# Third layer's attention: value products for two units at a time, and the next maxima ahead of the copy

### Which function is being tuned?

```python
def _L2_xattn_ref(image_embeds, latents, ln1_g, ln1_b, ln2_g, ln2_b, Wq, Wkv, Wo):
    ...                                  # 16 heads of 64
    x = layer_norm(image_embeds, ln1_g, ln1_b)      # (4, 77, 128)
    l = layer_norm(latents, ln2_g, ln2_b)           # (4, 512, 128)
    q = l @ Wq
    kv_in = jnp.concatenate([x, l], axis=1)
    kv = kv_in @ Wkv
    k, v = jnp.split(kv, 2, axis=-1)
    q, k, v = (to_heads(q), to_heads(k), to_heads(v))
    scale = 1.0 / np.sqrt(np.sqrt(DIM_HEAD))
    w = jnp.einsum('bhqd,bhkd->bhqk', q * scale, k * scale)
    w = jax.nn.softmax(w.astype(jnp.float32), axis=-1).astype(q.dtype)
    out = jnp.einsum('bhqk,bhkd->bhqd', w, v)
    out = out.transpose(0, 2, 1, 3).reshape(B, S_lat, INNER)
    return out @ Wo
```

### Which lines change?

The value products are made for two units (a duo) with 128 columns each, all five chunks together, after the transposes of every even unit. The split of the five chunks between VectorE's bank and ScalarE's bank goes from 2 and 3 to 3 and 2, ScalarE's two copies become one, and VectorE takes the maximum of unit u + 2 ahead of the copy for unit u. The sums of a pair of heads are taken two units earlier.

```diff
@@ -1546,11 +1546,11 @@
     H, D = 16, 64
     HP = H // 2
     CH = NT + 1
-    SPLIT = 2
+    SPLIT = 3
     PU = 2 * NT
     U = 2 * PU
-    QUADS = U // 4
-    PQ = PU // 4
+    DUOS = U // 2
+    PD = PU // 2
     TURNS = HP // 2
     BU = U * TURNS
     GROUPS = 2 * HP + 2 + 2 * CH
@@ -1570,7 +1570,7 @@
         qT = k.places["early_experts"][:].rearrange("p (h n) -> p h n", h=HP)
         k_stack, values = sb("k_stack", [P, H, EVEN_KEYS], F32R), sb("values", [P, CH, H * D])
         q_high, q_low = sb("q_high", [P, 2, 2, SEQ], F32R), sb("q_low", [P, 2, 2, SEQ], F32R)
-        probsT = sb("probsT", [P, 2, 2, CH, 2 * P])
+        probsT = sb("probsT", [P, 2, 2, CH, P])
 
         place, at = k.places["product_keys"], 2 * KEYS
         probs = place[:, 0:at].rearrange("p (a n) -> p a n", a=2)
@@ -1591,9 +1591,7 @@
             return ps[:, u % 2 * 2:u % 2 * 2 + 2, :].rearrange("p j n -> p (j n)")[:, keys]
 
         def turned_place(u):
-
-            i, j = u // 2 % 2, u % 2
-            return probsT[:, u // 4 % 2, j, :, i * P:(i + 1) * P]
+            return probsT[:, u // 2 % 2, u % 2, :, :]
 
         def act_takes(g):
 
@@ -1654,7 +1652,7 @@
 
                 pool.sem_inc(projected, GROUPS)
                 pool.sem_inc(scored, U)
-                pool.sem_inc(summed, QUADS)
+                pool.sem_inc(summed, DUOS)
                 with pool.Fori(0, B) as b:
                     hold(pool, projected, b * GROUPS + GROUPS)
                     nc.gpsimd.tensor_copy(inT[:, 0:SEQ], XNT[:, bass.ds(b * SEQ, SEQ)])
@@ -1678,7 +1676,7 @@
 
                     def place_values(hp):
 
-                        hold(pool, summed, (b * HP + hp) * PQ + PQ)
+                        hold(pool, summed, (b * HP + hp) * PD + PD)
                         hold(pool, q_placed, (b * HP + max(hp, 1) + 1) * PARTS)
                         nc.gpsimd.tensor_copy(v_place[:, hp % 2], values[:, :, hp * P:(hp + 1) * P]).then_inc(v_placed, 1)
 
@@ -1767,25 +1765,23 @@
                             if c == SPLIT - 1 or c == CH - 1:
                                 ins.then_inc(turned, 1)
 
-                    def sums(turn, quad, chunks):
-                        pair, i = quad // PQ, quad % PQ
-                        n = b * BU + turn * U + quad * 4 + 3
-                        if 0 in chunks:
-                            hold(pe, dve_took, 1 + n + 1)
-                            hold(pe, act_took, 1 + n + 1)
-                            if i == 0:
-
-                                hold(pe, v_placed, b * HP + turn * 2 + pair + 1)
-                                hold(pe, taken, b * HP + turn * 2 + pair + 1)
-                        for c in chunks:
+                    def sums(turn, duo):
+                        pair, i = duo // PD, duo % PD
+                        n = b * BU + turn * U + duo * 2 + 1
+                        hold(pe, dve_took, 1 + n + 1)
+                        hold(pe, act_took, 1 + n + 1)
+                        if i == 0:
+
+                            hold(pe, v_placed, b * HP + turn * 2 + pair + 1)
+                            hold(pe, taken, b * HP + turn * 2 + pair + 1)
+                        for c in range(CH):
                             n = P if c < NT else CTX
                             for j in range(2):
-                                ins = nc.tensor.matmul(ps[j * D:(j + 1) * D, 6, i * 2 * P:(i + 1) * 2 * P],
+                                ins = nc.tensor.matmul(ps[j * D:(j + 1) * D, 6, i * P:(i + 1) * P],
                                                        v_place[0:n, pair, c, j * D:(j + 1) * D],
-                                                       probsT[0:n, quad % 2, j, c, :], start=(c == 0),
+                                                       probsT[0:n, duo % 2, j, c, :], start=(c == 0),
                                                        stop=(c == CH - 1), tile_position=(0, j * D))
-                        if CH - 1 in chunks:
-                            ins.then_inc(summed, 1)
+                        ins.then_inc(summed, 1)
 
                     def turn_inverse(turn, pair):
                         hold(pe, widened, b * HP + turn * 2 + pair + 1)
@@ -1803,22 +1799,21 @@
                     scores(0, 1)
                     hold(pe, act_copied, b * ACT_OUT + ACT_OUT)
                     hold(pe, dve_copied, b * DVE_OUT + DVE_OUT)
-                    SUMMED = ((0, 1), (2,), (3,), (4,))
 
                     def body(turn, first, last):
                         for u in range(U):
                             ahead(scores, turn, u + 2, last)
                             turn_probs(turn, u)
-                            if u >= 4:
-                                sums(turn, u // 4 - 1, SUMMED[u % 4])
-                            elif not first:
-                                sums(turn - 1, QUADS - 1, SUMMED[u % 4])
+                            if u >= 2 and u % 2 == 0:
+                                sums(turn, u // 2 - 1)
+                            elif u == 0 and not first:
+                                sums(turn - 1, DUOS - 1)
                             if u == PU + 3:
                                 turn_inverse(turn, 0)
                             elif u == 3 and not first:
                                 turn_inverse(turn - 1, 1)
                         if last:
-                            sums(turn, QUADS - 1, range(CH))
+                            sums(turn, DUOS - 1)
                             turn_inverse(turn, 1)
 
                     turns(pe, body)
@@ -1872,13 +1867,13 @@
                     def copy_last(turn, u):
                         hold(act, turned, 4 + 2 * (b * BU + turn * U + u + 1))
 
-                        hold(act, summed, QUADS - 1 + b * (BU // 4) + turn * QUADS + u // 4)
+                        hold(act, summed, DUOS - 1 + b * (BU // 2) + turn * DUOS + u // 2)
                         out = turned_place(u)
-                        nc.scalar.copy(out[:, SPLIT:NT, :], ps[:, 5, 0:(NT - SPLIT) * P].rearrange("p (c n) -> p c n", n=P))
-                        nc.scalar.copy(out[0:CTX, NT, :], ps[0:CTX, 5, (NT - SPLIT) * P:(CH - SPLIT) * P]).then_inc(act_took, 1)
+                        nc.scalar.copy(out[:, SPLIT:CH, :],
+                                       ps[:, 5, 0:(CH - SPLIT) * P].rearrange("p (c n) -> p c n", n=P)).then_inc(act_took, 1)
 
                     def take_sums(turn, pair):
-                        hold(act, summed, QUADS + b * (BU // 4) + turn * QUADS + (pair + 1) * PQ)
+                        hold(act, summed, DUOS + b * (BU // 2) + turn * DUOS + (pair + 1) * PD)
                         out = heads_outT[:, bass.ds(turn * 2 + pair, 1), :].rearrange("p o n -> p (o n)")
                         nc.scalar.copy(out, ps[:, 6, :]).then_inc(taken, 1)
 
@@ -1888,9 +1883,9 @@
                         for u in range(U):
                             ahead(exponentials, turn, u + 1, last)
                             copy_last(turn, u)
-                            if u == PU + 3:
+                            if u == PU + 1:
                                 take_sums(turn, 0)
-                            elif u == 3 and not first:
+                            elif u == 1 and not first:
                                 take_sums(turn - 1, 1)
 
 
@@ -1936,7 +1931,7 @@
                     def copy_first(turn, u):
                         hold(dve, turned, 4 + 2 * (b * BU + turn * U + u) + 1)
 
-                        hold(dve, summed, QUADS - 1 + b * (BU // 4) + turn * QUADS + u // 4)
+                        hold(dve, summed, DUOS - 1 + b * (BU // 2) + turn * DUOS + u // 2)
                         nc.vector.tensor_copy(turned_place(u)[:, 0:SPLIT, :],
                                               ps[:, 4, 0:SPLIT * P].rearrange("p (c n) -> p c n", n=P)).then_inc(dve_took, 1)
 
@@ -1955,8 +1950,8 @@
 
                     def body(turn, first, last):
                         for u in range(U):
+                            ahead(row_max, turn, u + 2, last)
                             copy_first(turn, u)
-                            ahead(row_max, turn, u + 2, last)
                             if u % PU == PU - 1:
                                 invert(turn, u // PU)
                             if u == PU + 4:
```

### Where does the old version spend its time?

How to read it: one execution, slowest core, us unless ns; L and a number is a source line. 1 busy time by engine, 2 the same in 40 slices (tenths; PEclk the granted TensorE clock), 3 DMA queues, 4 the chain that set the end, 5 groups by cost and what they waited for, 6 DMA issues and landing times. The chain is left out here.

```text
span 2166.6 us, 43325 instructions
## 1 busy us (share of the span) xinstructions
PE 1844.3 (85%) x13052; PEld 1269.1 (59%) x13052; DVE 1263.8 (58%) x2891; ACT 1154.5 (53%) x2497; POOL 632.8 (29%) x552
## 2 busy tenths in 40 slices
PE   5689899789797887999999999999689699997452
PEld 4557556678787783665666566566455433334452
DVE  5633477348787856555554654655588677774221
ACT  4123355156554646785785785777257256664121
POOL 2000010147765743332232331332111311110333
PEclk9879899699999998999999999999799789999597
DMA  2200000000000000000000000000200000000101
GB/s 93 109 1 0 0 1 1 1 1 1 1 1 1 1 1 1 2 1 2 2 1 3 1 1 2 2 1 1 106 1 1 1 1 1 2 1 1 48 13 55
DMA packets 18757, 25.03 MB, mean 12 GB/s; under 512 B 1995, under 2 KB 15759, under 8 KB 17807
## 3 DMA queue, kind: packets, MB, share of 16 engines
q1 hardware_dynamic: 17551, 20.65, 2.8%
q0 software_dynamic: 1024, 2.10, 0.3%
HBM read 17.64 MB, written 5.11 MB: 10 GB/s over the span
## 5 line engine op out<-in xcount | busy, mean ns | idle before, releaser
L1350 POOL TENSOR_TENSOR l1f_sums<-l1f_sim 128x2048 f32<-128x2048 f32 x64 | 238.3, 3734 | 136.3 <-DVE l1f_chosen L1497 120.5
L1383 PE MATMUL ps<-l1f_diagonal,l1f_chosen 128*128 128x128 f32 x2048 | 239.9, 278 | 23.7 <-DVE l1f_chosen L1497 15.3
L1383 PEld LDWEIGHTS ps<-l1f_diagonal,l1f_chosen 128*128 128x128 f32 x2048 | 236.1, 194 | 33.1 <-DVE l1f_chosen L1497 17.5
L1940 DVE COPY l2x_probsT<-ps 128x256 f32<-128x256 f32 x256 | 108.7, 425 | 238.0 <-PE ps L1766 237.4
L1869 ACT ACTIVATE product_keys<-ps,l2x_neg_max 128x589 f32<-128x589 f32 x256 | 193.1, 754 | 64.0 <-DVE l2x_neg_max L1934 59.4
L1934 DVE TENSOR_REDUCE l2x_neg_max<-ps 128x1 f32<-128x589 f32 x256 | 194.6, 761 | 11.3 <-PE ps L1751 11.3
L2491 DVE TENSOR_REDUCE l3f_neg_max<-ps 128x2 f32<-128x1024 f32 x128 | 156.4, 1226 | 67.1 <-PE ps L2373 66.8
L1676 POOL TENSOR_TENSOR l2x_q_low<-early_experts,l2x_q_high 64x512 fp32r<-64x512 f32 x128 | 162.4, 1268 | 107.0 <-ACT l2x_q_high L1843 92.6
L1783 PE MATMUL ps<-l2x_probsT,product_keys 128*64 128x256 f32 (+1 forms) x1280 | 192.0, 398 | 1.0 <-ACT l2x_probsT L1878 1.0
L1766 PE MATMUL ps<-ident,product_keys 128*128 128x128 f32 (+1 forms) x1280 | 190.0, 278 | 1.3 <-ACT product_keys L1869 1.3
L1497 DVE SCALAR_TENSOR_TENSOR l1f_chosen<-l1f_sums,l1f_top,ps 128x1024 f32<-128x1024 f32 x128 | 157.6, 1273 | 34.8 <-ACT ps L1444 34.0
(11 more groups left out here) (432 smaller groups left out, 3481.8 us busy)
## 6 DMA issues: line engine op xcount, KB each, us to landing
early_experts<-in_l0f_w SPq DMA_DIRECT2D x2, 1024.0 KB
early_experts<-in_l3f_w SPq DMA_DIRECT2D x1, 2048.0 KB, 7.7
product_keys<-in_l3f_w SPq DMA_DIRECT2D x1, 2048.0 KB, 12.8
sorted_rows<-zeros SPq DMA_DIRECT2D x1, 1472.0 KB, 16.7
l3m_rows<-sorted_rows SPq DMA_DIRECT2D x4, 320.0 KB, 4.4
product_keys<-in_l1f_wq SPq DMA_DIRECT2D x1, 1024.0 KB, 7.1
product_keys<-in_l1f_wqT SPq DMA_DIRECT2D x1, 1024.0 KB, 9.1
sorted_y<-l3m_y SPq DMA_DIRECT2D x2, 512.0 KB, 3.2
```

The source lines that it names most:

```text
L1350: nc.gpsimd.tensor_tensor(sums[:, n % SUM_SLOTS].rearrange("p h (i j) -> p h i j", i=K), sim[:, t % 2, h:h + 2, :].unsqueeze(3).broadcast_ ...
L1383: ins = nc.tensor.matmul(TURNED[:, c * P:(c + 1) * P], chosen[:, n % CHOSEN_SLOTS, h % 2, c * P:(c + 1) * P], diagonal[:, t % 2, h, :], st ...
```

### How long did it take before?

| | us |
|---|---|
| median of 3 runs | 2169.49 (2166.07 to 2170.95) |
| the profiled execution's own time | 2168.51 |
| its span | 2166.6 |
| TensorE matmul busy, whole span | 1844.3 |
| VectorE busy | 1263.8 |
| ScalarE busy | 1154.5 |
| TensorE busy in 1210 to 1360 us (third batch of the changed loop) | 144.91 of 150.00 |
| VectorE busy in the same stretch | 77.05 |
| ScalarE busy in the same stretch | 104.32 |

### What was predicted before the run?

The prediction took TensorE to bound the attention loop. From 2169.5 us it took off 33 and 4 and added 38, giving 2170.5, then said 2172 us since half-wide products may be less efficient; range 2145 to 2202.

### Did it help?

The edit hardly moved the run time (+0.33%).

The changed kernel took 2175.99 us (median of 10 runs, 2170.08 to 2181.92) against 2169.26 us before on the same chip: a ratio of 1.0033, 95% interval 1.0021 to 1.0045. It is a little slower, by some 7 us, outside the noise but far less than either of the two large terms that the change moves.

The account below looks back on a forecast made before the run.

Parts of the forecast that it names:

- two large terms: In the attention loop, 33 us gained by grouped value products and 38 us given back waiting for VectorE's copy.
- TensorE is the bound in the loop, and a group of five half-wide chunks costs 1.24 us: In the attention loop TensorE runs without a pause; five half-wide chunks at 0.22 us plus 0.14 make 1.24 us.
- The route to slower that was feared most: In the value products, weight loads limit a half-wide chunk to 0.27 us instead of 0.22, adding 32 us: about 2203.
- A duo without waits takes 3.89 us, 0.26 less than two units before: TensorE's work on two units in the loop falls from 4.15 to 3.89 us, gaining 33 us over 128 duos.
- TensorE waits 0.4 us for VectorE's copy in 96 duos: Transposes after the unit without value products wait for their bank, except where inverses are turned: 38 us given back.
- The edges of batches gain 4 us: The shorter tail and start of a batch may add 4 us to the gain.
- ScalarE's saved copy gives nothing: ScalarE loses one copy per unit, but was not the bound, so no time is gained.
- If the wait does not arise, the time is near 2133 us: If TensorE does not wait for VectorE's copy in the loop, the gain stays and the kernel takes near 2133 us.

### Why was the prediction nearly right?

The main cause of the outcome: grouping all five chunks of the value products gains TensorE 0.33 us in every two units, and a new wait of TensorE's transposes for VectorE's copy, 0.48 us in three of four such pairs, takes it all back. The transposes wait because the copy empties the bank that they write, and it now comes after the next maximum and is three chunks wide. With VectorE's copy put back ahead of the maxima the kernel fell from 2176.0 to 2158.2 us; with its copy put back to two chunks alone, to 2162.3; with both, to 2152.1. That last kernel got back 24 of the some 46 us of the wait; the rest went to waits for ScalarE, told below.

The prediction was 2172 us, as good as no change, from 33 us gained, 4 gained at the edges of batches and 38 given back. The measured time was 2176.0 us, 6.7 slower than the 2169.3 before and inside the stated range. The mechanism was right; that the forecast came within 4 us of the result was partly luck, since its two large terms were both too small. Point by point (a duo is a pair of units with one group of value products; a turn is 16 units, 33.95 us before and 34.28 after in the loop's steady part; the inverses of the softmax sums are turned, that is transposed, in one duo of four):

- *TensorE is the bound in the loop, and a group of five half-wide chunks costs 1.24 us.* Right: start to start it was 1.24. The route to slower that was feared most, 0.27 us for a half-wide chunk because of weight loads, did not happen.
- *A duo without waits takes 3.89 us, 0.26 less than two units before.* Mis-sized. Without its wait it is 4.29 - 0.48 = 3.81. Transposes followed by scores take 0.49, not 0.53, and scores take 0.72 and 0.69, not 0.73. The 0.53 had no row behind it; in the kernel before, at the start of the third batch, transposes to scores is 0.49 as well (1209.54 to 1210.03). Two units before are (33.95 - 2 x 0.41) / 8 = 4.14, the 0.41 being the turned inverses. The gain is 0.33 x 128 = 42 us, not 33.
- *TensorE waits 0.4 us for VectorE's copy in 96 duos.* The mechanism, its place and the count of 96 were right; the size was 0.48, since TensorE is ready at 1.90 instead of 1.96 and sees the copy 0.15 after its end instead of 0.1. That is 46 us. Where the inverses are turned, 0.03 of wait is left (that duo is 4.28 as well: 3.81, and 0.44 that the inverses add), which with the 0.03 that the inverses now take more adds 2 us: 48 us in place of 38.
- *The edges of batches gain 4 us.* They gained 0.7: a loop is four turns and 5.4 us before, four turns and 5.2 after. Three duos in each batch that take 0.1 to 0.16 us longer than the rest are in the 5.2.
- *ScalarE's saved copy gives nothing.* Nothing speaks against it: ScalarE's busy time fell by 51.7 us over the span, and with its casts cut as well the changed kernel stayed at 2176.9, so ScalarE had room. One copy in place of two was not run alone.

The sum as measured: -42 + 48 - 1 = +5 us, and the loops give +4.6. Two terms too small by 9 and 10 us had cancelled. The other 2 us of the 6.7 are not settled; stretches of lower granted clock between the loops, as seen in the profiled execution, are of that size (1.9 and 2.2 us each), but other kernels had them too. The changed kernel with shortened casts, whose loop takes the same 142.35 us, had none there in its profiled execution, and its span was 2171.1 us, 4.5 above the 2166.6 of the kernel before: what the loops give, and no more. Its median was 2176.9 all the same.

*If the wait does not arise, the time is near 2133 us*, the prediction said in passing. That step failed. With the wait for VectorE's copy removed in the steady part, by the old order and the old split, the kernel ran at 2152.1. A duo is uneven, one unit of 1.2 us of TensorE work and one of 2.6, and in the short one something else is late as soon as VectorE is not: there the scores waited for ScalarE's exponential, behind a 0.62 us cast. Cutting the casts brought 4 us more, and then a wait for ScalarE's copy was left, now three chunks wide: 0.11 us in most duos without inverses, some 11 us in all by estimate. The latter was argued from rows and not tested.

On the rule behind the wait: the Trainium skill, page "PSUM — Partial Sum Buffer", section "PSUM bank collisions raise a hardware error", has it that two engines must not use the same bank in the same partitions at once and that the hardware does not hold them apart, so software has to wait. No run here shows what happens without the wait. On the merged copy: the page "Perfetto Trace Analysis" of the Trainium skill, section "Optimizing Scalar/DVE Operations", says that grouping work into larger operations can improve throughput if the engine is saturated. ScalarE was not: it was busy for 113.3 of 170 us in the third batch. The trace agrees as far as it goes: two copies of 0.37 and 0.26 us became one of 0.37, with one chunk of keys less, and the changed kernel did not come out faster.

### What carries over to other kernels?

Bunching work on the bounding engine makes fewer groups, but it also strips the units between the bunches of the work that hid their hand-overs: price each hand-over in the shortest unit, not in the mean. Where the next unit's work waits for a bank that has only one buffer, the copy that frees the bank goes ahead of work that can wait, and it is kept short (18 and 14 us here, each alone). Where all units are alike the other order may be free, or even better: it gained 6 us in the kernel before. When a change of two or three parts comes out even, run the parts singly: here one of them without the other two was 18 us faster than the kernel before.

### What did the runs show that was not expected?

Maxima first made the kernel before faster by 5.7 us without changing its steady turn: the gain was 1.4 us at the edges of each batch, most of it at the start, where fewer scores wait for an exponential.

Nearly every duo of the changed kernel took 4.28 or 4.29 us (three in each batch took 4.39 to 4.45), with or without the 0.44 us that turned inverses add and with or without ScalarE's casts. The chain from scores over maximum and copy to the next transposes took 2.37 or 2.38 us in both kinds of duo, and TensorE's own work in that time was 1.90 or 2.34. An equal period under unequal work points to such a chain between two engines. With the copy shortened by 0.13 us the two kinds parted: mostly 4.15 us without inverses, 4.28 or 4.29 with them.
